# A graph-network layer with two layer norms at its end: the norms' additions moved to TensorE and VectorE, a variance to ScalarE, and GpSimd left out

## The edit

GpSimd takes no part in the last stage. TensorE forms x + beta in PSUM: a matmul with the identity copies x, and a second one, of a row of ones with beta, adds beta to it. The PSUM banks are a ring of four chunks. VectorE subtracts the mean and multiplies by gamma in one operation, then multiplies by the inverse deviation, adds x + beta from PSUM and takes the row sum in a second one. ScalarE squares the centred rows with a row sum for the second variance, takes both square roots and applies the second norm. VectorE's second statistics and ScalarE's first normalisation are gone. In the diff, the declarations of the semaphores are left out.

```diff
--- before.py
+++ after.py
@@ -134,11 +134,16 @@
         tab_out = n_sum[:].rearrange("p c r h -> p c (r h)")[:, :, 0:2 * H]
         n_x = sb("n_x", [P, NS, NR, H])
+        n_sq = sb("n_sq", [P, NR, H])
         n_bn = sb("n_bn", [P, 2, NR, 6])
-        n_mv = sb("n_mv", [P, 2, NS, NR, 2])
+        n_mv = sb("n_mv", [P, NS, NR, 2])
         n_sd = sb("n_sd", [P, 2, NS, NR])
-        n_rs = sb("n_rs", [P, 2, NS, NR])
-        n_nm = sb("n_nm", [P, 2, NS, NR])
+        n_rs = sb("n_rs", [P, NS, NR])
+        n_tot = sb("n_tot", [P, NS, NR])
+        n_nm = sb("n_nm", [P, NS, NR])
+        n_var = sb("n_var", [P, NS, NR])
+        n_rs2 = sb("n_rs2", [P, NS, NR])
+        n_nb = sb("n_nb", [P, NS, NR])
         with ExitStack() as early:
             x_raw = early.enter_context(nc.sbuf_tensor("x_raw", [P, 2, 2, XN], F32))
@@ -194,15 +199,18 @@
...
@@ -211,6 +219,14 @@
         STATS_AT = (10, 20, 24)
         NC = NCHUNKS + 1
+        XB = 4
+        def xb_ps(c, r):
+            pair = ((ps_hb[:, 0], ps_hb[:, 1]), (ps_gb[:, 0], ps_gb[:, 1]), (ps_cb[:, 0], ps_cb[:, 1]),
+                    (ps_sb[:, 0], ps_mb[:, 0]))[c % XB]
+            return pair[r // 2][:, (r % 2) * H:(r % 2 + 1) * H]
         def skewed(steps):
@@ -331,7 +347,7 @@
                 q, (rows, R, at) = c % NS, norm_rows(c)
                 if c >= NS:
-                    sp.wait_ge(n_mid_done, c - NS + 1)
+                    sp.wait_ge(n_xb_done, c - NS + 1)
                 sp.dma_start(n_x[0:rows, q, 0:R, :], x[at, :].rearrange("(p r) f -> p r f", r=R)).then_inc(n_x_loaded[q], 16)
             def load_sum(c):
@@ -348,7 +364,7 @@
             def store(c):
                 q, (rows, R, at) = c % NS, norm_rows(c)
-                sp.wait_ge(n_applied[1], c + 1)
+                sp.wait_ge(n_applied, c + 1)
                 sp.dma_start(out[at, :].rearrange("(p r) f -> p r f", r=R), n_sum[0:rows, q, 0:R, :]).then_inc(n_stored[q], 16)
@@ -455,29 +471,43 @@
                 msg_high(q - 1)
                 copy_sum(q - 1, ps * WINS + (WINS - 1), (WINS - 1) % 2)
-            def deviation(norm):
-                def step(c):
-                    rows, R, _ = norm_rows(c)
-                    act.wait_ge(n_mv_done[norm], c + 1)
-                    nc.scalar.activation(n_sd[0:rows, norm, c % NS, 0:R], n_mv[0:rows, norm, c % NS, 0:R, 1], ACT.Sqrt,
-                                         bias=eps_t[0:rows, :]).then_inc(n_sd_done[norm], 1)
-                return step
-            def apply(norm):
-                def step(c):
-                    rows, R, _ = norm_rows(c)
-                    q = c % NS
-                    act.wait_ge(n_nm_done[norm], c + 1)
-                    for r in range(R):
-                        last = nc.scalar.activation(n_sum[0:rows, q, r, :], n_sum[0:rows, q, r, :], ACT.Identity,
-                                                    scale=n_rs[0:rows, norm, q, r:r + 1], bias=n_nm[0:rows, norm, q, r:r + 1])
-                    last.then_inc(n_applied[norm], 1)
-                return step
-            skewed([(deviation(0), 0), (apply(0), 0), (deviation(1), 2), (apply(1), 3)])
+            def variance(c):
+                rows, R, _ = norm_rows(c)
+                q = c % NS
+                act.wait_ge(n_nm_done, c + 1)
+                for r in range(R):
+                    last = nc.scalar.activation(n_sq[0:rows, r, :], n_sum[0:rows, q, r, :], ACT.Square, scale=1.0 / H ** 0.5,
+                                                bias=n_nm[0:rows, q, r:r + 1], accum_out=n_var[0:rows, q, r:r + 1])
+                last.then_inc(n_var_done, 1)
+            def apply(c):
+                rows, R, _ = norm_rows(c)
+                q = c % NS
+                act.wait_ge(n_nb_done, c + 1)
+                for r in range(R):
+                    last = nc.scalar.activation(n_sum[0:rows, q, r, :], n_sum[0:rows, q, r, :], ACT.Identity,
+                                                scale=n_rs2[0:rows, q, r:r + 1], bias=n_nb[0:rows, q, r:r + 1])
+                last.then_inc(n_applied, 1)
+            def deviation(c):
+                rows, R, _ = norm_rows(c)
+                act.wait_ge(n_mv_done, c + 1)
+                nc.scalar.activation(n_sd[0:rows, 0, c % NS, 0:R], n_mv[0:rows, c % NS, 0:R, 1], ACT.Sqrt,
+                                     bias=eps_t[0:rows, :]).then_inc(n_sd_done[0], 1)
+            def deviation2(c):
+                rows, R, _ = norm_rows(c)
+                act.wait_ge(n_var_done, c + 1)
+                nc.scalar.activation(n_sd[0:rows, 1, c % NS, 0:R], n_var[0:rows, c % NS, 0:R], ACT.Sqrt,
+                                     bias=eps_t[0:rows, :]).then_inc(n_sd_done[1], 1)
+            skewed([(deviation, 0), (variance, 1), (deviation2, 1), (apply, 2)])
         @block.tensor
         def _(pe):
@@ -601,6 +631,26 @@
                 core(q - 1, (QUADS - 1) % 2)
                 segment(q - 2, (QUADS - 2) % 2, gc - 1, 2)
                 segment(q - 1, (QUADS - 1) % 2, gc, 0, last=True)
+            def residual(c):
+                rows, R, _ = norm_rows(c)
+                q = c % NS
+                pe.wait_ge(n_x_loaded[q], 16 * (c // NS + 1))
+                if c >= XB:
+                    pe.wait_ge(n_mid_done, c - XB + 1)
+                for r in range(R):
+                    out_ps = xb_ps(c, r)[0:rows, :]
+                    nc.tensor.matmul(out_ps, ident[0:rows, 0:rows], n_x[0:rows, q, r, :], start=True, stop=False)
+                    mm = nc.tensor.matmul(out_ps, ones[0:1, 0:rows], beta_b[0:1, :], start=False, stop=True)
+                mm.then_inc(n_xb_done, 1)
+            pe.wait_ge(sum_copied, (more + 1) * WINS)
+            pe.wait_ge(scales_loaded, 16 * 2)
+            for c in range(NC):
+                residual(c)
         @block.vector
         def _(dve):
@@ -742,59 +792,79 @@
                     select(q, o % 2, dst_rel[:, o * TPQ:(o + 1) * TPQ])
                     msg_low(q)
-            def moments(norm):
-                def step(c):
-                    rows, R, _ = norm_rows(c)
-                    q = c % NS
-                    if norm == 0:
-                        dve.wait_ge(n_loaded[q], 16 * (c // NS + 1))
-                    else:
-                        dve.wait_ge(n_mid_done, c + 1)
-                    for r in range(R):
-                        last = nc.vector.bn_stats(n_bn[0:rows, norm, r, :], n_sum[0:rows, q, r, :])
-                    last.then_inc(n_bn_done[norm], 1)
-                return step
-            def mean_var(norm):
-                def step(c):
-                    rows, R, _ = norm_rows(c)
-                    dve.wait_ge(n_bn_done[norm], c + 1)
-                    for r in range(R):
-                        last = nc.vector.bn_aggr(n_mv[0:rows, norm, c % NS, r, :], n_bn[0:rows, norm, r, :])
-                    last.then_inc(n_mv_done[norm], 1)
-                return step
-            def inverse(norm):
-                def step(c):
-                    rows, R, _ = norm_rows(c)
-                    dve.wait_ge(n_sd_done[norm], c + 1)
-                    nc.vector.reciprocal(n_rs[0:rows, norm, c % NS, 0:R],
-                                         n_sd[0:rows, norm, c % NS, 0:R]).then_inc(n_rs_done[norm], 1)
-                return step
-            def shift(norm):
-                def step(c):
-                    rows, R, _ = norm_rows(c)
-                    dve.wait_ge(n_rs_done[norm], c + 1)
-                    nc.vector.scalar_tensor_tensor(
-                        out=n_nm[0:rows, norm, c % NS, 0:R], in0=n_mv[0:rows, norm, c % NS, 0:R, 0], scalar=-1.0,
-                        in1=n_rs[0:rows, norm, c % NS, 0:R], op0=ALU.mult, op1=ALU.mult).then_inc(n_nm_done[norm], 1)
-                return step
+            def moments(c):
+                rows, R, _ = norm_rows(c)
+                q = c % NS
+                dve.wait_ge(n_loaded[q], 16 * (c // NS + 1))
+                for r in range(R):
+                    last = nc.vector.bn_stats(n_bn[0:rows, c % 2, r, :], n_sum[0:rows, q, r, :])
+                last.then_inc(n_bn_done, 1)
+            def mean_var(c):
+                rows, R, _ = norm_rows(c)
+                dve.wait_ge(n_bn_done, c + 1)
+                for r in range(R):
+                    last = nc.vector.bn_aggr(n_mv[0:rows, c % NS, r, :], n_bn[0:rows, c % 2, r, :])
+                last.then_inc(n_mv_done, 1)
+            def inverse(c):
+                rows, R, _ = norm_rows(c)
+                dve.wait_ge(n_sd_done[0], c + 1)
+                nc.vector.reciprocal(n_rs[0:rows, c % NS, 0:R], n_sd[0:rows, 0, c % NS, 0:R]).then_inc(n_rs_done, 1)
+            def center_scale(c):
+                rows, R, _ = norm_rows(c)
+                q = c % NS
+                dve.wait_ge(n_mv_done, c + 1)
+                for r in range(R):
+                    v = n_sum[0:rows, q, r, :]
```

(61 more changed lines are left out.)

## The program it belongs to

```python
def layernorm(x, eps=1e-5):                    # over the last axis
    return (x - mean(x)) / sqrt(var(x) + eps)

ei   = concatenate([x[src], edge_attr], -1)    # (106250, 320)
core = maximum(ei @ W1 + b1, 0) @ W2 + b2      # (106250, 256)
gate = sigmoid(ei @ Wg + bg)
agg  = segment_sum(gate * core, dst, 6250)     # (6250, 256)
o    = agg + x
o    = (o - mean(o)) * rsqrt(var(o) + 1e-5) * gamma + beta
out  = layernorm(x + o)                        # all float32
```

## Where the time went without the edit

| | |
|---|---|
| time, median of 3 runs | 1538.94 us (1538.13 to 1542.47) |
| profiled execution: time / span | 1540.61 us / 1538.3 us |
| busy over the span | PE 91%, DVE 73%, ACT 73%, POOL 73% |
| chain that ended last, by engine | PE 90%, DVE 6%, DMA 2%, ACT 1% |
| gather loop ends, last sums land | about 1443 us |
| last stage | 1443.4 to 1538.3 us |

### One profiled run, no edit

How to read it: one execution, slowest core, us unless ns; L and a number is a source line. 1 busy time by engine, 2 the same in 40 slices (tenths; PEclk the granted TensorE clock), 3 DMA queues, 4 the chain that set the end, 5 groups by cost and what they waited for, 6 DMA issues and landing times.

```text
span 1538.3 us, 37139 instructions
## 1 busy us (share of the span) xinstructions
PE 1396.2 (91%) x13612; PEld 1322.9 (86%) x13612; DVE 1124.7 (73%) x1600; ACT 1124.5 (73%) x1256; POOL 1120.2 (73%) x946
## 2 busy tenths in 40 slices
PE   6959999999999999999999999999999999999200
PEld 4749999999999999999999999999999999999100
DVE  4536777777777777777777777777777777777697
ACT  2117777777777777777777777777777777777366
POOL 1337777777777777777777777777777777775464
PEclk9979999999999999999999999999999999999655
DMA  9967777777777777777777777777777777776363
GB/s 289 338 223 215 206 196 193 194 194 193 194 194 194 194 194 195 193 194 194 198 194 194 196 194 191 192 193 191 191 193 194 193 193 195 192 194 188 99 210 116
DMA packets 125190, 303.43 MB, mean 197 GB/s; under 512 B 18924, under 2 KB 57286, under 8 KB 125045
## 3 DMA queue, kind: packets, MB, share of 16 engines
q0 software_dynamic: 76640, 227.34, 54.9%
q1 hardware_dynamic: 48229, 75.48, 16.3%
q10 hardware_dynamic: 288, 0.26, 0.1%
HBM read 274.48 MB, written 34.93 MB: 201 GB/s over the span
## 4 chain that ended last, share of the span: by engine, by line
PE 90%; DVE 6%; DMA 2%; ACT 1%; issue 0%; POOL 0%; SPq 0%; ACTq 0%; POOLq 0%; DVEq 0%
PE ps_cb L557 41%; PE ps_sb L571 14%; PE ps_hb L537 12%; PE ps_gb L546 10%; PE ps_hb L522 9%; PE ps_hb L509 4%; DVE n_bn L755 2%; DVE n_nm L783 2%; DVE n_sum L793 1%; DMA x_raw<-in_xT 1%; DMA node_sum<-win_sum,sum_idx 0%; DMA node_table<-n_sum 0%; DVE n_mv L765 0%; ACT n_sum L474 0%; DMA gat<-node_table,src_idx 0%
## 5 line engine op out<-in xcount | busy, mean ns | idle before, releaser
L817 POOL DMA_INDIRECT gat<-node_table,src_idx x832 | 921.8, 1108 | 273.7 <-issue 255.4
L557 PE MATMUL ps_cb<-w_hi,h_hi 128*128 128x256 f32 x1664 | 491.3, 295 | 1.5 <-ACT ps_cb L396 1.3
L557 PE MATMUL ps_cb<-w_hi,h_lo 128*128 128x256 f32 x1664 | 469.4, 282 | 0.0
L557 PE MATMUL ps_cb<-w_lo,h_hi 128*128 128x256 f32 x1664 | 469.1, 282 | 0.0
L693 DVE SCALAR_TENSOR_TENSOR h_lo<-ps_hb,h_hi 128x1024 fp32r<-128x1024 f32 x208 | 254.8, 1225 | 250.0 <-ACT h_hi L422 250.0
L396 ACT ACTIVATE ps_cb<-b_b 128x1024 f32<-128x1024 f32 x208 | 214.3, 1030 | 206.5 <-DVE msg L663 206.5
L557 PEld LDWEIGHTS ps_cb<-w_hi,h_hi 128*128 128x128 f32 x1664 | 313.4, 188 | 29.7 <-ACT ps_cb L396 1.9
L663 DVE TENSOR_TENSOR msg<-ps_cb,gate 128x1024 f32<-128x1024 f32 x208 | 254.7, 1225 | 85.3 <-PE ps_cb L557 85.1
L557 PEld LDWEIGHTS ps_cb<-w_lo,h_hi 128*128 128x128 f32 x1664 | 313.5, 188 | 0.0
L557 PEld LDWEIGHTS ps_cb<-w_hi,h_lo 128*128 128x128 f32 x1664 | 313.4, 188 | 0.0
L667 DVE TENSOR_TENSOR m_lo<-msg,m_hi 128x1024 fp32r<-128x1024 f32 x208 | 253.7, 1220 | 2.1 <-ACT m_hi L403 2.1
(11 more groups left out here) (73 smaller groups left out, 2009.9 us busy)
## 6 DMA issues: line engine op xcount, KB each, us to landing
ea_raw<-in_eaT SPq DMA_DIRECT2D x138, 192.0 KB
gat<-node_table,src_idx POOLq DMA_INDIRECT x832
node_table<-n_sum SPq DMA_DIRECT2D x48, 256.0 KB, 6.7
n_x<-in_x SPq DMA_DIRECT2D x16, 384.0 KB, 4.7
n_sum<-node_sum SPq DMA_DIRECT2D x16, 384.0 KB, 3.5
out<-n_sum SPq DMA_DIRECT2D x16, 384.0 KB, 2.5
x_raw<-in_xT SPq DMA_DIRECT2D x6, 896.0 KB, 10.0
node_sum<-in_x SPq DMA_DIRECT2D x6, 896.0 KB
```

Of the source, the lines that this page charges most:

```text
L557: mm = nc.tensor.matmul(ps_c[:, t, :], a[:, p, t // 2, c, (t % 2) * P:(t % 2 + 1) * P], b[:, c, :], start=False, stop=(t % 2 == 1 and n == ...
L817: nc.gpsimd.indirect_dma_start(gat[:, i, t, :], None, node_table, bass.IndirectOffsetOnAxis(ap=src_idx[:, col:col + 1], axis=0)).then_inc( ...
```

## On the chip

The edit cost 1.3% of the run time.

| | before | after |
|---|---|---|
| time, median of 4 runs | 1539.95 us (1538.13 to 1542.47) | 1559.51 us (1558.89 to 1561.41) |
| ratio after / before, 95% interval | | 1.0126 [1.0111, 1.0141] |
| last stage, first statistics to end | 1443.4 to 1538.3 us | 1441.4 to 1557.2 us |
| one full chunk | 5.29 us | 6.90 us |

The kernel became 1.3% slower. The gather loop is as before; the last stage grew from 94.9 to 115.8 us. First the head of the page after, with its slices and the chain that ended last: TensorE's chain share has risen from 90% to 95% and VectorE's has fallen from 6% to 1%.

What follows compares the result with a forecast made beforehand. VectorE was taken to bound the last stage at 4.0 us per chunk: fifteen full chunks save 1.2 us each, 18 us, less 1 us for semaphores and TensorE's start, giving 1522 us, range 1514 to 1531.

Steps and rivals of the forecast that it cites:

- The forecast of VectorE at 4.0 us per chunk and ScalarE at up to 3.9: Last stage: VectorE needs 4.0 us per chunk instead of 5.29; ScalarE 3.4 us, or 3.9 with row sums charged.
- The premise that GpSimd's work delays VectorE: Last stage before: most of the 1.9 us per chunk in two 128x3 shifts is delay by GpSimd's multiply and add.
- Six FP32 matmuls of four passes each, 2.6 us per chunk at the high clock or 5.1 at the low: TensorE, last stage: x + beta takes six matmuls per chunk, priced at 0.11 or 0.21 us per 256-column pass.
- The high clock for most of the stage: TensorE starts near 1436 us, four chunks ahead, mostly at the high clock; staying low would give about 1530 us.
- The rival that ScalarE would swap its function table: Square against Sqrt: two 1.28 us loads per chunk, ScalarE about 6 us, kernel about 1551 us; slower overall had chance 0.04.

## Review

### Why the prediction was wrong

The main cause of the measured slowdown is the order of TensorE's matmuls in the new stage. For each row of 256, an identity matmul over 128 rows is followed by a beta matmul over one row. Each change of the number of rows costs TensorE about 0.29 us at the low clock, six times per chunk, and the stream with a change at every matmul ran at a granted clock of 0.50 (1.2 GHz) although TensorE was busy without a gap. So a chunk took 6.90 us of TensorE instead of VectorE's 5.29 us before, and the kernel 1559.51 us instead of 1539.95. Only ordering the same matmuls as three over 128 rows and then three over one row gave 1519.98 us; leaving the order and giving beta's matmul 128 rows gave 1519.35 us.

- **The forecast of VectorE at 4.0 us per chunk and ScalarE at up to 3.9: right, in part by luck.** With beta's matmul left out, VectorE was busy 20.00 of 20 us at 3.85 us per chunk, and ScalarE 18.44 of 20, 3.55 us. Two parts of VectorE's sum were off and cancelled: the three operations that subtract the mean and multiply by gamma took 1.18 us, not 1.0, and the four tiny ones 0.3 us, not 0.6. The forecast of 1522 us for a stage bound by VectorE is within 3 us of what three variants took: 1520.22 us without beta's matmul, 1519.98 us with the matmuls grouped, and 1519.35 us with 128 rows throughout.
- **The premise that GpSimd's work delays VectorE: right.** With only the beta addition put back on GpSimd the kernel took 1540.03 us, ratio 0.9994 to before. One VectorE operation beside the add took 1.67 us instead of 0.47.
- **Six FP32 matmuls of four passes each, 2.6 us per chunk at the high clock or 5.1 at the low: the failed step.** The passes are right: with 128 rows throughout, matmuls start 0.86 us apart at the low clock, 5.1 us per chunk. But the sum took the columns alone, as if weight loads always hid behind the matmul before. Here the load that changes the number of rows waits: 6 x 0.86 = 5.1 us, and 6 x 0.29 = 1.7 us more, against 6.90 measured. In the Trainium skill, "FP8 and Floating Point Precision", TensorE Precision Notes, true FP32 takes four passes; an estimate from that, 4 x 256 columns at 1.2 GHz, is 0.853 us, and the trace agrees (0.86 us).
- **The high clock for most of the stage: also failed.** It stood at 0.50 for all of the stage's matmuls. With forty matmuls of 128 rows run ahead of them, the clock was raised to 1.00, but about 6 us into the alternating stream it fell back to 0.50, with TensorE busy throughout; that kernel took 1560.31 us. At 1.00 one matmul, a pair of instructions, took 0.63 us (0.43 with 128 rows throughout). By an estimate from that, a chunk at 1.00 would take 3.8 us of TensorE, just under VectorE's limit. The prediction had priced the low clock alone: 5.1 us per chunk, 1530 us. It took the low clock and the exposed loads together to reach 1559.5.
- **The rival that ScalarE would swap its function table: it did not.** The stage had one table load of 1.28 us, ahead of its first use, as before.

The extra time is the time of one load. At the low clock the loads behind a change took 283 to 288 ns, against 0.29 us more per change; at 1.00 loads took 181 to 189 ns, against 0.19 us more. In the slow kernel such a load starts with its matmul, and with 128 rows throughout it starts 0.43 us ahead of it. On what holds the load back, the Trainium skill, "TensorE: Matmul & The Clock Gate", The mechanism, says in one place that a weight load overlaps matmuls in flight only when its row group differs. The runs differ: among matmuls of 128 rows with changing weights the loads were hidden, with pairs at 0.86 us, and it was the change from 128 rows to one, and back, that exposed them. The measurement decides. The same page, LDWEIGHTS, says that a load's time goes by its columns, not by its rows. The trace agrees: on average 308 ns over one row and 310 over 128 in the slow kernel, so the extra time isn't a longer load.

What in the array makes the load wait is not shown, nor whether numbers of rows between 1 and 128 do the same. The clock was told from the granted clock alone. That the alternating stream goes with the low clock is shown by five kernels. It was 0.50 in the changed kernel, in the one with the forty matmuls from about 6 us behind them on, and with one pass per matmul (0.50 from 1434 to 1496 us, TensorE busy for 80% of it); it rose to 1.00 with the matmuls grouped and with 128 rows throughout. The reason is not shown.

### What to carry to other kernels

Work moved to an idle engine must be priced as the stream it will be, with its own pace per chunk against the pace of the engine that it relieves; four passes of columns were 5.1 us of the 6.90, and the rest were loads that no matmul hid. Keep matmuls of unlike numbers of rows in groups, or widen the narrow ones (1/128 over 128 rows cost no more than 1 over one row: 0.86 us per matmul at the low clock against 1.15 in the alternating stream), above all where TensorE is close to the limit. When TensorE is busy 100% and its weight loads show "issue" idle time, as here 0.65 us for each pair of loads against 0.10 with 128 rows throughout, look at what changes from one load to the next.

### What was unexpected in the hardware

- A change between a 128-row and a one-row matmul cost about 0.3 us at the low clock, with one pass (0.51 us between starts against 0.21 in the gather loop) as with four (1.15 against 0.86), and 0.19 us at the high one with four (0.63 against 0.43 us).
- A TensorE that is busy 20.00 of 20 us can stand at a granted clock of 0.50 for over 100 us (1440 to 1546 us in the changed kernel), and fall from 1.00 to it in such a stream.
- With x + beta back on GpSimd, a VectorE operation with two inputs in SBUF that takes 0.47 us alone took 1.67 us when it started while the add ran: it ended 0.28 us behind the add's end (1484.46 and 1484.18 us).
